# Graph network: the sigmoids of the dense units are written to PSUM, the unit sums use one bank during layer 0, and three lags are shortened

**Profiler page.** One profiled execution on the slowest core, in us unless ns is written; L12 is line 12 of the kernel. 1 busy time (PEld: TensorE's weight loads), 2 busy tenths in 40 slices (PEclk: granted clock), 3 DMA queues, 4 the chain that ended last, 5 costly groups with the idle time before them and its releaser, 6 DMA issues.

```text
span 2475.7 us, 41895 instructions
## 1 busy us (share of the span) xinstructions
PE 2021.6 (82%) x13511; PEld 1552.1 (63%) x13511; DVE 1970.5 (80%) x6582; ACT 1187.1 (48%) x2424; POOL 1641.6 (66%) x1621
## 2 busy tenths in 40 slices
PE   3766767667777778797698989899899898989996
PEld 3666666656666666666566666666666666655555
DVE  6866667667787878787698989989899898968766
ACT  2322323242434445454364655555555655668645
POOL 4777777777777777777777777777777777700000
PEclk9887888888988999899899999999999999999998
DMA  5433433434344445455355565555656556545401
GB/s 145 131 102 108 115 110 113 115 98 143 106 129 129 130 130 135 137 137 142 110 145 154 139 164 143 156 152 139 168 148 177 143 149 169 157 110 134 113 1 53
DMA packets 397222, 320.48 MB, mean 129 GB/s; under 512 B 233917, under 2 KB 344209, under 8 KB 396374
## 3 DMA queue, kind: packets, MB, share of 16 engines
q1 hardware_dynamic: 341526, 209.33, 29.8%
q0 software_dynamic: 51584, 105.75, 17.1%
q10 hardware_dynamic: 3892, 2.71, 0.5%
HBM read 214.17 MB, written 103.47 MB: 128 GB/s over the span
## 4 chain that ended last, share of the span: by engine, by line
POOL 33%; PE 27%; DVE 15%; issue 14%; ACT 7%; ACTq 3%; DMA 1%; POOLq 0%; DVEq 0%; SPq 0%
POOL space L669 33%; PE psum L1023 12%; PE psum L952 5%; DVE factors L1307 4%; DVE space L1287 4%; DVE space L1288 2%; DVE space L1281 2%; PE psum L967 2%; PE psum L981 2%; ACTq L761 2%; ACT factors L775 2%; DVE wide L1319 1%; PE psum L1127 1%; PE psum L1064 1%; ACT wide L763 1%
## 5 line engine op out<-in xcount | busy, mean ns | idle before, releaser
L669 POOL DMA_INDIRECT space<-in_x,index x1612 | 1640.1, 1017 | 520.5 <-issue 487.1
L1023 PE MATMUL psum<-factors,messages 128*128 128x481 f32 (+1 forms) x1568 | 762.4, 582 | 70.6 <-DVE factors L1307 68.7
L967 PEld LDWEIGHTS psum<-space 128*128 128x128 f32 x3224 | 492.9, 219 | 390.6 <-DMA space<-in_x,index 248.5
L952 PEld LDWEIGHTS psum<-space 128*128 128x128 f16 x6448 | 569.7, 105 | 224.5 <-issue 153.2
L967 PE MATMUL psum<-space 128*128 128x112 f32 x3224 | 519.6, 306 | 232.8 <-DMA space<-in_x,index 232.7
L952 PE MATMUL psum<-space 128*128 128x182 f16 (+1 forms) x6448 | 655.0, 255 | 38.3 <-ACT space L744 33.5
L1287 DVE TENSOR_SCALAR space<-key_iota,words 128x686 f16<-128x686 f16 x1548 | 630.7, 407 | 50.6 <-PE psum L952 50.1
L744 ACT ACTIVATE space<-psum 128x481 f16<-128x481 f32 (+1 forms) x808 | 415.3, 549 | 488.5 <-PE psum L952 488.5
L1307 DVE TENSOR_TENSOR factors<-factors,counts_in 128x481 f32<-128x481 f32 (+1 forms) x784 | 489.2, 635 | 164.5 <-ACT factors L775 163.4
L775 ACT ACTIVATE factors<-wide,messages 128x481 f32<-128x481 f32 (+1 forms) x784 | 511.9, 680 | 15.0 <-PE psum L1023 8.9
L1281 DVE TENSOR_SCALAR space<-iota,words 128x112 f32<-128x112 f32 x1548 | 477.2, 358 | 46.6 <-PE psum L967 42.7
(11 more groups left out here) (147 smaller groups left out, 923.5 us busy)
## 6 DMA issues: line engine op xcount, KB each, us to landing
count_table<-space SPq DMA_DIRECT2D x202, 453.2 KB
counts_in<-count_table SPq DMA_DIRECT2D x50, 841.8 KB
space<-in_x,index POOLq DMA_INDIRECT x1612
counts_in<-count_table SPq DMA_DIRECT2D x68, 360.8 KB
counts_in<-count_table SPq DMA_DIRECT2D x20, 481.0 KB
counts_in<-count_table SPq DMA_DIRECT2D x12, 601.2 KB
counts_in<-count_table SPq DMA_DIRECT2D x5, 721.5 KB
counts_in<-count_table SPq DMA_DIRECT2D x7, 453.2 KB
```

What stands on the lines that cost most here:

```text
L669: pool.indirect_dma_start(out=gathered[:, s, t, :], out_offset=None, in_=x, in_offset=bass.IndirectOffsetOnAxis(ap=index[:, tile:tile + 1] ...
L952: last = nc.tensor.matmul(to[:, 0:blocks, TILE_START[t]:TILE_START[t] + TILE_WINDOW], lo_hot[:, t, :], key_hot[:, t, keys].rearrange("p (h ...
L967: nc.tensor.matmul(to[:, :, TILE_START[t]:TILE_START[t] + TILE_WINDOW], gathered[:, s, t, :], select[:, n % SELECT_SLOTS, :].rearrange("p ...
L1023: nc.tensor.matmul(psum[:, UNIT_BANK + item.index % 2, 0:n], messages[:, b * MSG:b * MSG + FEAT], factors[:, u % FACTORS, 0:n], start=(b = ...
```

**Starting point.**

- median of the runs: 2470.46 us
- the profiled execution's own time: 2477.46 us
- span of the profile: 2475.7 us
- mean granted TensorE clock: 0.931
- PE busy (TensorE matmul): 2021.6 us (82%)
- DVE busy (VectorE): 1970.5 us (80%)
- POOL busy (GpSimd): 1641.6 us (66%)
- ACT busy (ScalarE): 1187.1 us (48%)
- chain that ended last: POOL 33%, PE 27%, DVE 15%, issue 14%, ACT 7%

**Reference program.**

```python
# layer 0
msg = sum_r where(rel_type == r, x[src] @ rel_emb[r], 0) * edge_weight
x = layernorm(x + segment_sum(msg, dst))
# layer 1
att = sigmoid(x[src] @ W_att[:d] + x[dst] @ W_att[d:] + b_att)
messages = (x[src] @ W_msg + b_msg) * att
aggregated = segment_sum(messages, dst)
# GRU cell on (aggregated, x), batch norm over the nodes, residual, layernorm
```

**Change tried.** ScalarE writes each unit's sigmoids into a PSUM bank, and VectorE multiplies from there into the ring of factors in SBUF; the wait for a free place in the ring moves from ScalarE to VectorE. Units placed before slot `(GROUPS + 2) * SLOTS` all use sigmoid bank 6 and unit sum bank 5; later ones take turns over four sigmoid banks (6, 1, 2, 3) and two sum banks (5, 4). The three lags go from 3, 6, 2 to 2, 4, 1 slots. Three small operations in the set-up shift the targets of the last group's unused rows.

```diff
--- before.py
+++ after.py
@@ -35,6 +35,8 @@
 STEP_NODES = 31
 LOW_SLACK = 24
 HIGH_SLACK = 64
+
+LAST_COLS = TILE_START[LAST_TILES - 1] + TILE_WINDOW
 SELECT = RELS * TILE_WINDOW
 
 BLOCKS = -(-NODES // P)
@@ -72,9 +74,9 @@
 WORD_STORES = 4
 RING = 8
 SLOTS = 16
-FACTOR_LAG = 3
-PRODUCT_LAG = 6
-ADD_LAG = 2
+FACTOR_LAG = 2
+PRODUCT_LAG = 4
+ADD_LAG = 1
 UNIT_SLOTS = (0, 3, 5, 8, 11, 13)
 DENSE_BEGIN = 0
 
@@ -284,7 +286,7 @@
         bases = sb("bases", [P, TRIPLES * TRIPLE])
         steps_1 = sb("steps_1", [P, TRIPLES])
         steps_2 = sb("steps_2", [P, TRIPLES])
-        row_of = sb("row_of", [P, 4])
+        row_of = sb("row_of", [P, 5])
         case = sb("case", [P, 2])
 
 
@@ -316,7 +318,7 @@
         gen_minus = gen_part(P).bitcast(I32)
 
         psum = ctx.enter_context(nc.psum_tensor("psum", [P, 8, 512], F32))
-        SUM_BANK, COUNT_BANK, UNIT_BANK, MISC_BANK = 0, 1, 5, 7
+        SUM_BANK, COUNT_BANK, UNIT_BANK, SIGMOID_BANK, MISC_BANK = 0, 1, 5, 6, 7
 
 
         pads_set = sem("pads_set")
@@ -452,6 +454,15 @@
                 earliest = max(earliest, units[before.unit + before.blocks - 1][0] + FACTOR_LAG + 1)
             assert earliest < units[item.unit][0] + FACTOR_LAG
             load_at.setdefault(earliest, []).append(item)
+
+        late = (GROUPS + 2) * SLOTS
+        sigmoid_bank = [SIGMOID_BANK if place < late else (SIGMOID_BANK, 1, 2, 3)[u % 4]
+                        for u, (place, item, b) in enumerate(units)]
+        unit_bank = [UNIT_BANK if units[item.unit][0] < late else (UNIT_BANK, 4)[item.index % 2] for item in items]
+
+        def last_of(banks, n):
+
+            return max([m for m in range(n) if banks[m] == banks[n]], default=None)
         turns = max(max(add_at) // SLOTS + 1, GROUPS + 3)
         hits_before = [sum(len(block_triples(n)) for n in range(b)) for b in range(BLOCKS + 1)]
 
@@ -770,9 +781,10 @@
                     k = item.panel
                     act.wait_ge(misc_read, MISC["queries", k] + 1)
                     act.wait_ge(misc_read, MISC["messages", b] + 1)
-                    if u >= FACTORS:
-                        act.wait_ge(factors_used, u - FACTORS + 1)
-                    nc.scalar.activation(factors[:, u % FACTORS, 0:panel_groups(k) * WINDOW], query_w[:, panel_cols(k)],
+                    before = last_of(sigmoid_bank, u)
+                    if before is not None:
+                        act.wait_ge(factors_made, before + 1)
+                    nc.scalar.activation(psum[:, sigmoid_bank[u], 0:panel_groups(k) * WINDOW], query_w[:, panel_cols(k)],
                                          ACT.Sigmoid, bias=messages[:, b * MSG + FEAT:(b + 1) * MSG])\
                       .then_inc(sigmoids_made, 1)
 
@@ -1016,11 +1028,12 @@
 
                 def multiply(u):
                     _, item, b = units[u]
-                    if b == item.first and item.index >= 2:
-                        pe.wait_ge(items_added, item.index - 1)
+                    before = last_of(unit_bank, item.index)
+                    if b == item.first and before is not None:
+                        pe.wait_ge(items_added, before + 1)
                     pe.wait_ge(factors_made, u + 1)
                     n = panel_groups(item.panel) * WINDOW
-                    nc.tensor.matmul(psum[:, UNIT_BANK + item.index % 2, 0:n], messages[:, b * MSG:b * MSG + FEAT],
+                    nc.tensor.matmul(psum[:, unit_bank[item.index], 0:n], messages[:, b * MSG:b * MSG + FEAT],
                                      factors[:, u % FACTORS, 0:n], start=(b == item.first),
                                      stop=(b == item.first + item.blocks - 1)).then_inc(factors_used, 1)
 
@@ -1240,12 +1253,15 @@
                  v.tensor_copy(base_row[:, :], bases[:, 0:GROUPS]),
                  v.tensor_sub(steps_1[:, :], triples[:, 1, :], triples[:, 0, :]),
                  v.tensor_sub(steps_2[:, :], triples[:, 2, :], triples[:, 1, :]),
+                 v.tensor_scalar(row_of[:, 4:5], row_of[:, 0:1], float(LAST_COLS), -16384.0, ALU.is_ge, ALU.mult),
                  v.tensor_add(row_of[:, 3:4], row_of[:, 1:2], row_of[:, 2:3]))
             step(v.tensor_copy(case_i[:, :], case[:, 1:2]),
                  v.scalar_tensor_tensor(targets[:, :], steps_1[:, :], row_of[:, 1:2], triples[:, 0, :], ALU.mult, ALU.add),
                  v.scalar_tensor_tensor(row_of[:, 3:4], row_of[:, 3:4], -float(WINDOW), row_of[:, 0:1], ALU.mult, ALU.add))
             step(v.scalar_tensor_tensor(targets[:, :], steps_2[:, :], row_of[:, 2:3], targets[:, :], ALU.mult, ALU.add))
             step(v.tensor_scalar(targets[:, :], targets[:, :], row_of[:, 3:4], None, ALU.add))
+            last_target = targets[:, TRIPLES - 1:TRIPLES]
+            step(v.tensor_add(last_target, last_target, row_of[:, 4:5]))
             dve.drain().then_inc(base_ready, 1)
 
             for t in range(0, PAIR_TILES, 2):
@@ -1303,14 +1319,17 @@
                     if b == item.first:
                         dve.wait_ge(counts_here[item.index % 3], 16 * (item.index // 3 + 1))
                     dve.wait_ge(sigmoids_made, u + 1)
+                    if u >= FACTORS:
+                        dve.wait_ge(factors_used, u - FACTORS + 1)
                     factor = factors[:, u % FACTORS, 0:n * WINDOW].rearrange("p (g w) -> p g w", g=n)
-                    v.tensor_mul(factor, factor, item_counts(item)[:, :, columns(b - item.first, WINDOW)])\
+                    sigmoid = psum[:, sigmoid_bank[u], 0:n * WINDOW].rearrange("p (g w) -> p g w", g=n)
+                    v.tensor_mul(factor, sigmoid, item_counts(item)[:, :, columns(b - item.first, WINDOW)])\
                      .then_inc(factors_made, 1)
 
                 def add_item(item):
                     dve.wait_ge(factors_used, item.unit + item.blocks)
                     to = sums_w[:, panel_cols(item.panel)]
-                    products = psum[:, UNIT_BANK + item.index % 2, 0:panel_groups(item.panel) * WINDOW]
+                    products = psum[:, unit_bank[item.index], 0:panel_groups(item.panel) * WINDOW]
                     if item.first == 0:
                         dve.wait_ge(words_stored, 16 * WORD_STORES)
                         v.tensor_copy(to, products).then_inc(items_added, 1)
```

**Estimate beforehand.** GpSimd's gathers were taken to pace layer 0, with TensorE and VectorE nearly full late in it. From 2470 us, 46 us early and about 4 us late were subtracted, giving 2420 us, range 2372 to 2475.

**Effect.** The kernel now needs 3.7% more time.

The changed kernel takes 2568.48 us, median of 4 runs (2563.0 to 2574.42), against 2472.78 us before (4 runs, 2468.22 to 2476.78). The ratio is 1.0374, 95% interval 1.0344 to 1.0404: slower by 96 us. The forecast was 2420 us.

The account below looks back on a forecast made before the run.

Parts of the forecast that it names:

- GpSimd paces layer 0 with 1612 gathers: Layer 0: gathers fall from 1017 to about 955 ns once the multiply reads sigmoids from PSUM, removing 100 us of GpSimd time.
- about 46 us on the path, before 1400 us: Layer 0 before 1400 us, where TensorE and VectorE have room: about 46 us of saved gather time shortens the kernel.
- Multiply to multiply takes near 1.45 us in lockstep: Layer 0, one sigmoid bank: about 0.65 + 0.69 us and two handoffs separate multiplies, near 1.45 us by estimate.
- The lockstep stalls VectorE perhaps 0.5 us a group: Layer 0, where only two selects lie between multiplies: VectorE stalls about 0.4 us, perhaps 0.5 us a group, hidden early.
- Late, it eats most of the hidden gain: Layer 0 from 1400 us: stalls use up most of a 54 us gather gain mostly hidden under TensorE and VectorE; about 4 us counted.
- The waits of the shorter lags and the single sum bank: Layer 0: these add waits of the same size as VectorE's stall of perhaps 0.5 us a group.
- The tail stays: The tail, on TensorE, keeps several banks, so its time was claimed not to change.
- The strongest rival in the forecast: GpSimd's slowing is not from the second SBUF read; lockstep costs 0.5 us in some 70 late groups: 2505 us; no separate chance.

**Why the prediction was wrong.**

The main cause of the 96 us: with a single PSUM bank for sigmoids, each sigmoid starts only after the multiply before it (lockstep). This wait alone, added to a kernel with the short lags and sigmoids in SBUF, costs 72 us (2517.87 to 2589.54 us); added to the kernel before with nothing else changed, it costs 190 us (2485.16 to 2675.62 us). The shorter lags (fewer slots between the steps of a unit) alone cost 41 us and the single sum bank 12 us more. All three orders together, with the sigmoids left in SBUF, cost 116 us (2485.16 to 2601.37), and the sigmoids in PSUM gave back about 21. The opposite trial, sigmoids in PSUM with a second bank during layer 0, was not run.

- *GpSimd paces layer 0 with 1612 gathers; they are slowed by the multiply's second SBUF input, and with sigmoids in PSUM they take about 955 ns.* Right, but for a slip of no weight in a product (1612 x 1.32 us is 2128 us, not 2125). They fell from 1017 to 965 ns, and GpSimd's busy time in gathers by 85 us (1640.1 to 1555.5). With the three orders of the change but the sigmoids left in SBUF, the gather took 1038 ns. In the trace of the kernel before, the 363 gathers that start while such a multiply runs take 1101 ns on average and the others 993; in the changed kernel, the 310 that do take 948 ns and the others 969. The Trainium skill, "SBUF — State Buffer", section "Who interferes with whom", says that a VectorE instruction with two SBUF inputs contends with GpSimd instructions that read SBUF, and that one with a single SBUF input, outside VectorE's two-port modes, does not; the 1038 and 965 ns agree.
- *Of this, about 46 us on the path, before 1400 us.* Right for that stretch, but only about half of it lasted. At 1400 us the changed kernel had done 1077 gathers, and the one that differs by the sigmoids' place had done 1045: 32 gathers, or about 43 us by estimate at 1.34 us each (the kernel before was 0.5% slower on that one's chip, which makes up some 7 us of them). At the end the sigmoids in PSUM were worth about 21 us by the ratios.
- *Multiply to multiply takes near 1.45 us in lockstep.* Right: the timeline shows 1.47 us.
- *The lockstep stalls VectorE perhaps 0.5 us a group and hides early under GpSimd.* Near: added to the short lags, it cost 17 us by 1400 us. From there to the last gather it cost another 44 us, 0.6 us in each of some 70 groups, so its size was not far off either. The last 13 us came after the last gather.
- *Late, it eats most of the hidden gain, and costs about 4 us.* This step failed. The forecast had put some 54 us of the gathers' gain late, where it was hidden since TensorE and VectorE were nearly full, and set the late stalls against it, which left about 4 us. But time that GpSimd saves and nobody waits for cannot pay for a stall of the engines that set the pace: there each stall adds to the time. From 1400 us to the last gather, the three orders together cost about 76 us (91 us behind the kernel before at the last gather, 15 of them by 1400 us; the slower chip makes up some 4 of the 76).
- *The waits of the shorter lags and the single sum bank are of the same size.* They were sized along with the lockstep and set against the same hidden gain. The lags alone cost 41 us (2477.2 to 2517.87). One sum bank added 12 us (to 2530.18).
- *The tail stays.* Not quite: from the last layer-0 matmul to the end took 314 us (2572.6 - 2258.9), not 287 us. With the short lags alone it took 304 us, and with the lockstep added to them 315 us, so 17 of the 27 us go with the lags and the rest with the lockstep.

What the runs put in the failed step's place: late in layer 0 TensorE and VectorE had no time to spare (from 1800 to 1900 us they were busy 96 and 97% in the kernel before), and the ring of five factor tiles in SBUF, into which ScalarE had written the sigmoids, was not spare memory. It let ScalarE make sigmoids ahead, up to three in one burst. With one sigmoid place, ScalarE waited 401.7 us for multiplies, in 453 waits, and TensorE waited more for VectorE: 98.7 us for multiplies where it had been 68.7, and 100.8 us for the adds of the sums. From 1400 to 2100 us, gathers fell from 521 to 471, and over the span GpSimd waited 166.5 us for TensorE where it had waited 4.0 us. The granted clock there fell from 0.98 to 0.96; by estimate, 2% of 605.54 us of TensorE's work, that is at most 12 us.

Through the copies of counts, which stand behind the sigmoids in ScalarE's queue, the lockstep costs most with the old lags. With one sigmoid bank and the old lags the kernel took 2623.81 us, against 2568.48 us with the short ones (ratios 1.0578 and 1.0374), and TensorE's wait for these copies was 125.0 us. With the short lags it was 29.2 us, no more than the 33.5 us of the kernel before. So the short lags soften the lockstep, at a price of 41 us that they have on their own, and in the changed kernel late copies are no large part of the loss. How its loss divides over the other waits is open.

The strongest rival in the forecast named the same lockstep, at 0.5 us in each of some 70 late groups. That was near for the lockstep's late part (44 us), but it tied the loss to the gathers not getting faster and left out the lags and the tail. Both came at once: the gathers got faster and the kernel slower.

**What to carry to other kernels.**

When a ring between two engines shrinks to one buffer, don't price it as producer plus consumer against the distance of two uses. Ask what else stands in the producer's queue behind the new wait, who waits for that, and whether the engines that the wait delays have time to spare. One such wait cost here 72 us with short lags and 190 us with long ones. A stall of a full engine cannot be paid from time saved on one that has time to spare. A wait table names the last releaser: the 86 us wait for the add under one sum bank was worth 12 us, since the wait for multiplies fell by 83 us in exchange. And a gain on the engine that sets the pace is worth its size only up to the next full engine: 85 us less in gathers gave about 21 us.

**What the runs showed of the hardware.**

- Where VectorE reads one input from PSUM, not both from SBUF, GpSimd's indirect gathers take 963 and 965 ns on average, in two kernels; with both in SBUF they take 1010 to 1038 ns in six. The fastest single ones are alike, 940 ns before and 938 ns after. The multiply itself gets no faster with one input in PSUM: 635 ns on average (median 648) in the kernel before, 639 (median 653) in the changed one.
- ScalarE's sigmoid of 128 x 481 values takes 665 ns (median) into PSUM and 689 ns into SBUF in the kernel before; with the three orders of the change and the sigmoids in SBUF it takes 697 ns. The Trainium skill, "ScalarE: Activation LUTs", section "Step-by-step: what each stage is for", says that PSUM is ScalarE's faster destination; the traces agree, by 24 and 32 ns.
